# Attention B projects with stationary weight columns and passes query and key parts through DRAM; copies and expert loads in another order

### What does this kernel compute?

```python
x = x + attn_a(layernorm(x)); x = x + ffn(layernorm(x))
x = x + attn_b(layernorm(x)); x = x + ffn(layernorm(x))     # x is 8 x 512 x 256, float32
def attn_b(x, W_qkv, b_qkv, W_out, b_out, rel_bias):        # 16 heads of 16
    q, k, v = (x @ W_qkv + b_qkv).reshape(B, S, 3, 16, 16)[:, :, 0:3]
    scores = einsum('bihd,bjhd->bhij', q, k) / 4 + rel_bias[clip(i - j + 256, 0, 512)]
    return einsum('bhij,bjhd->bihd', softmax(scores), v).reshape(B, S, D) @ W_out + b_out
def ffn(x, ...):                                            # 1 shared expert, 2 of 8 routed
    shared = silu(x @ Ws1) * (x @ Ws3) @ Ws2
    routed = einsum('tef,efd,te->td', silu(x @ We1) * (x @ We3), We2, w)
    return (shared + routed) / 3
```

### What does the change do?

In attention B the weight columns become the stationary operand, so that queries and keys leave the projection already transposed (a chunk of 128 features by 128 tokens). GpSimd (in the prologue ScalarE and VectorE) splits them in two instructions of 512 elements; four transfers store the parts in DRAM, and four and eight transfers load the keys and the spread queries from there. The sixteen transposes and four copies per tile are gone. VectorE's copy of transposed exponentials stands in front of the bias addition of its block, ScalarE's copy a block sooner. The last tiles are unrolled, without work for tiles beyond the last. Loads at the start have another order, and the bias table comes in two parts. In both feed-forward layers an expert that replaces another is loaded in eight pieces, two under way at a time, and a residual addition moves from the front of one step to the end of the step ahead of it.

```diff
-        LAG = 5
-        PE_QK, PE_OUT, PE_XT, PE_WO, PE_OT, PE_V = 1, 3, 5, 6, 8, 10
-        PE_T = {10: 0, 12: 1, 13: 2, 15: 3}
-        PE_PV, ACT_O = 11, 12
-        ACT_OUT, ACT_XT = 2, 3
-        ACT_T = {9: 0, 12: 2, 14: 3}
-        DVE_STATS, DVE_QK, DVE_Y, DVE_O, DVE_V, DVE_T1 = 1, 3, 7, 8, 10, 13
+        PE_LAG, ACT_LAG, DVE_LAG = 5, 4, 6
+        PE_QK, PE_OUT, PE_WO, PE_XT, PE_V, PE_OT = (0, 3), 1, 5, 6, 9, 12
+        PE_PV, ACT_O = 11, 10
+        ACT_OUT, ACT_XT = 0, 6
+        DVE_STATS, DVE_QK, DVE_Y, DVE_V, DVE_O = 1, 3, 5, 9, 13
...
+            def store_parts(j, k):
+                wait(sp, hi_ready, j + 1)
+                wait(sp, lo_ready, j + 1)
+                for part in range(2):
+                    for half in range(2):
+                        sp.dma_start(hl_d[k % BODY, half, :, :, :, part, :].rearrange("n i d t -> (i d) n t"),
+                                     hl_T[half * 64:(half + 1) * 64, k % 4, part, :, :, :]
+                                     .rearrange("p m c t -> p (m c) t").bitcast(F32)).then_inc(hl_stored[k % 2], 16)
+            def load_k(j, k):
+                at = k % IB * P
+                wait_apart(sp, hl_stored[k % 2], 4 * own(j, k))
+                wait_apart(sp, k_moved[k % 2], 4 * own(j, k) - 64)
+                wait_apart(sp, s_done, 16 * (j - k % IB - IB))
+                for half in range(2):
+                    rows = hl_d[k % BODY, half, KD:2 * KD, :, :, :, :].rearrange("c i d b t -> (d b) (c i) t")
+                    for a in range(2):
+                        lo = half * 64 + a * 32
+                        sp.dma_start(k_T[lo:lo + 32, k // IB % 2, :, at:at + P].bitcast(F32), rows)\
+                            .then_inc(k_moved[k % 2], 16)
+            def load_q(j, k):
+                wait_apart(sp, s_done, 16 * (j - 1))
+                for half in range(2):
+                    for a in range(2):
+                        rows = hl_d[k % BODY, half, 0:KD, :, :, a, :].rearrange("c i d t -> d (c i) t")
+                        for b in range(2):
+                            lo = half * 64 + a * 32 + b
+                            sp.dma_start(q_apart[lo:lo + 32 - b:2, k % 2, half * 8:half * 8 + 8, :].bitcast(F32), rows)\
+                                .then_inc(q_moved[k % 2], 16)
...
             def step(i, k):
-                if not isinstance(i, int) or i + 1 < N:
-                    move_q(i + 1, k + 1)
-                load_x(i + AHEAD + 3, k + AHEAD + 3)
+                if to_come(i, 1):
+                    load_q(i + 1, k + 1)
+                if to_come(i, AHEAD + 3):
+                    load_x(i + AHEAD + 3, k + AHEAD + 3)
+                if not has(i, 1):
+                    for h in range(0, HEADS, 2):
+                        load_tables(h, True)
+                if to_come(i, AHEAD):
+                    store_parts(i + AHEAD, k + AHEAD)
+                    load_k(i + AHEAD, k + AHEAD)
...
+            def split(j, k):
+                wait(pool, qk_ready, j + 1)
+                wait_apart(pool, hl_stored[k % 2], 4 * own(j, k) - 128)
+                nc.gpsimd.tensor_scalar(hl_T[:, k % 4, 0, :, :, :].rearrange("p m c t -> p (m c) t"),
+                                        qk_T[:, k % 2, :, :], 1.0, None, ALU.mult).then_inc(hi_ready, 1)
+                wait(pool, hi_ready, j + 1)
+                nc.gpsimd.tensor_tensor(hl_T[:, k % 4, 1, :, :, :].rearrange("p m c t -> p (m c) t"),
+                                        qk_T[:, k % 2, :, :],
+                                        hl_T[:, k % 4, 0, :, :, :].rearrange("p m c t -> p (m c) t").bitcast(F32),
+                                        ALU.subtract).then_inc(lo_ready, 1)
...
+                    if (s - DVE_LAG) % 2 == 1 and has(16 * i + s, DVE_LAG):
+                        copy_et(i, s - DVE_LAG)
                     add_bias(i, k, s)
-                    if (s - LAG) % 2 == 0 and has(16 * i + s, LAG + 1):
-                        copy_et(i, s - LAG - 1)
...
+            def project_qk(j, k, m):
...
+                for n in range(m * KD, (m + 1) * KD):
+                    for c in range(KD):
+                        last = nc.tensor.matmul(chunk(QK(j), n), w_qkv[:, c, n * P:(n + 1) * P], xn_T[:, k % 2, c, :],
+                                                start=c == 0, stop=c == KD - 1)
+                if m == 1:
+                    last.then_inc(qk_ps, 1)
...
-            def transpose_parts(j, n):
...
-                load_expert(sp, e)
+                slot = ring[:, e % SLOTS, :].bitcast(F32)
+                for n in range(PIECES):
+                    if n > 1:
+                        sp.wait_ge(piece_loaded[n % 2], 16 * (PIECES // 2 * (e - SLOTS) + n // 2))
...
             for q in range(STEPS):
-                if q >= KF + LAG and q % KF == LAG:
-                    u = (q - LAG) // KF - 1
+                shared_hid(q)
+                if q + 1 >= KF + LAG and (q + 1) % KF == LAG:
+                    u = (q + 1 - LAG) // KF - 1
                     add_residual(GT * u)
                     add_residual(GT * u + 1)
-                shared_hid(q)
```

More of the change, by code:

```diff
@@ L763, in build_attention_b @@
         w_o = sb("w_o", [P, KD, D])
[L764 removed]
+        b_v = sb("b_v", [P, D])
+        b_cols = sb("b_cols", [P, 2 * KD])
         b_o = sb("b_o", [P, D])
@@ L773, in build_attention_b @@
         xn_T = sb("xn_T", [P, 2, KD, P])
-        qk = sb("qk", [P, 2 * D])
-        parts = sb("parts", [P, 2, HEADS, 4, DH])
-        q_T = sb("q_T", [P, HEADS // 2, SEQ], F32R)
+        qk_T = sb("qk_T", [P, 2, 2 * KD, P])
+        hl_T = sb("hl_T", [P, 4, 2, 2, KD, P], F32R)
         q_apart = sb("q_apart", [P, 2, HEADS, P], F32R)
@@ L810, in build_attention_b @@
         v_ps = sem("v_ps")
+        v_ready = sem("v_ready")
         qk_ready = sem("qk_ready")
-        v_ready = sem("v_ready")
         hi_ready = sem("hi_ready")
[L814 to L817, removed]
+        lo_ready = sem("lo_ready")
+        hl_stored = [sem(f"hl_stored{p}") for p in range(2)]
+        k_moved = [sem(f"k_moved{p}") for p in range(2)]
         q_cleared = sem("q_cleared")
@@ L844, in run, with to_come, at_most @@
                 step(k, k)
-            with eng.Fori(1, N // BODY) as u:
+            with eng.Fori(1, N // BODY - 1) as u:
                 for k in range(BODY):
                     step(BODY * u + k, k)
+            for k in range(BODY):
+                step(N - BODY + k, k)
+        def to_come(i, ahead):
+            return not isinstance(i, int) or i + ahead < N
+        def at_most(j):
+            return min(j, N) if isinstance(j, int) else j
         def has(i, back):
             return not isinstance(i, int) or i >= back
-        LAG = 5
-        PE_QK, PE_OUT, PE_XT, PE_WO, PE_OT, PE_V = 1, 3, 5, 6, 8, 10
-        PE_T = {10: 0, 12: 1, 13: 2, 15: 3}
-        PE_PV, ACT_O = 11, 12
-        ACT_OUT, ACT_XT = 2, 3
-        ACT_T = {9: 0, 12: 2, 14: 3}
-        DVE_STATS, DVE_QK, DVE_Y, DVE_O, DVE_V, DVE_T1 = 1, 3, 7, 8, 10, 13
+        PE_LAG, ACT_LAG, DVE_LAG = 5, 4, 6
[3 more added lines that the diff above has]
+        DVE_STATS, DVE_QK, DVE_Y, DVE_V, DVE_O = 1, 3, 5, 9, 13
         def group_of(s, first):
@@ L872, in in_prologue, with chunk, place @@
             return isinstance(j, int) and j < AHEAD
[L874 to L892, removed]
+        def chunk(a, n):
+            return a[:, n * P:(n + 1) * P]
+        def place(h):
+            return h // 4 % 2 * 8 + h // 8 * 4 + h % 4
         def own(j, k):
             return 8 * (j - k % 2) + 16
+        skewed = ext_d[:, P - 1:P - 1 + P * (EXT - 1)].rearrange("h (p w) -> p h w", w=EXT - 1)
         @block.sync
@@ L900, in load_x @@
             def load_x(j, k):
-                tile = j % N if isinstance(j, int) else sp.snap(j % N, min_val=0, max_val=N - 1)
                 wait(sp, xn_ready, j - 1)
[L904 to L909, removed]
-                wait_apart(sp, s_done, 16 * (j - 1))
[L911 to L914, removed]
+                sp.dma_start(x_t[:, k % 2, :], x_in[bass.ts(j, P), :]).then_inc(x_loaded[k % 2], 16)
@@ new lines, in _ @@
+            load_x(0, 0)
+            sp.dma_start(b_cols[:], b_qkv_d[0:2 * D].rearrange("(n p) -> p n", p=P),
+                         allow_slow_non_contiguous=True).then_inc(wqk_loaded, 16)
+            sp.dma_start(w_qkv[:, :, 0:2 * D], W_qkv[:, 0:2 * D].rearrange("(k p) n -> p k n", p=P))\
+                .then_inc(wqk_loaded, 16)
+            load_x(1, 1)
+            sp.dma_start(w_qkv[:, :, 2 * D:3 * D], W_qkv[:, 2 * D:3 * D].rearrange("(k p) n -> p k n", p=P))\
+                .then_inc(wv_loaded, 16)
@@ new lines, in _ @@
+            sp.dma_start(b_v[:], b_qkv_d[2 * D:3 * D].partition_broadcast(P)).then_inc(wv_loaded, 16)
+            load_x(2, 2)
+            load_tables(0, False)
+            load_tables(2, False)
+            load_x(3, 3)
+            load_x(4, 4)
+            store_parts(0, 0)
+            load_x(5, 5)
```

(172 more changed lines are left out.)

116 lines of the change are left out of this document (53 added, 63 removed).

### What does the profiler show before the change?

One profiled execution on the slowest core, in us unless ns is written; L12 is line 12 of the kernel. 1 busy time (PEld: TensorE's weight loads), 2 busy tenths in 40 slices (PEclk: granted clock), 3 DMA queues, 4 the chain that ended last, 5 costly groups with the idle time before them and its releaser, 6 DMA issues. The chain is left out here.

```text
span 2400.4 us, 63509 instructions
## 1 busy us (share of the span) xinstructions
PE 2235.5 (93%) x17580; PEld 1761.8 (73%) x17581; DVE 1655.8 (69%) x4290; ACT 1356.4 (57%) x3083; POOL 1227.2 (51%) x1539
## 2 busy tenths in 40 slices
PE   7999999879999999957999999998997999999997
PEld 4555555369988888835777777777775999888886
DVE  7999999766754444536888887887885676544443
ACT  5999999754233223315777777777774533222222
POOL 5788888551635556654333433433333243555564
PEclk9999999989999999988999999999998999999999
DMA  4777777653545443333111111111113354444432
GB/s 126 186 194 193 186 193 192 155 175 114 174 112 134 121 103 55 55 101 115 45 44 47 38 44 42 44 44 38 48 44 95 116 170 168 105 102 108 100 55 42
DMA packets 229027, 253.38 MB, mean 106 GB/s; under 512 B 24322, under 2 KB 195074, under 8 KB 224706
## 3 DMA queue, kind: packets, MB, share of 16 engines
q1 hardware_dynamic: 196770, 194.58, 28.2%
q0 software_dynamic: 27264, 37.46, 9.6%
q10 hardware_dynamic: 4800, 18.88, 2.1%
HBM read 134.62 MB, written 82.41 MB: 90 GB/s over the span
## 5 line engine op out<-in xcount | busy, mean ns | idle before, releaser
L2392 PE MATMUL f_bank<-f_ring,f_late_r 128*128 x1704 | 459.1, 405 | 3.5 <-issue 3.5
L1153 DVE CUSTOM_DVE_ANT_0 ab_e_t<-ab_s,ab_toep 128x512 f32<-128x512 f32 x512 | 346.9, 688 | 130.7 <-PE ab_s L1307 129.9
L1063 ACT ACTIVATE ab_e_t<-ab_e_t,ab_neg_max 128x512 f32<-128x512 f32 x512 | 363.3, 721 | 23.1 <-DVE ab_neg_max L1153 22.5
L435 ACT ACTIVATE aa_e_t<-aa_s,aa_neg_max 128x512 f32<-128x512 f32 x512 | 349.8, 708 | 32.7 <-DVE aa_neg_max L512 32.1
L512 DVE TENSOR_REDUCE aa_neg_max<-aa_s 128x1 f32<-128x512 f32 x512 | 333.2, 677 | 20.6 <-PE aa_s L640 18.6
L2392 PEld LDWEIGHTS f_bank<-f_ring,f_late_r 128*128 128x128 f32 x1704 | 301.3, 189 | 60.1 <-issue 6.5
L1315 PE MATMUL ab_et<-ab_ident_r,ab_e_t 128*128 128x128 f32 x2048 | 319.2, 279 | 21.6 <-DVE ab_e_T L1163 19.1
L989 POOL TENSOR_SCALAR ab_parts<-ab_qk 128x512 fp32r<-128x512 f32 x68 | 100.6, 1497 | 446.1 <-DVE ab_qk L1131 446.0
L1315 PEld LDWEIGHTS ab_et<-ab_ident_r,ab_e_t 128*128 128x128 f32 x2048 | 231.3, 141 | 91.7 <-ACT ab_e_t L1063 41.8
L1928 ACT ACTIVATE f_gate<-f_bank 128x512 f32<-128x512 f32 x142 | 84.9, 598 | 356.8 <-PE f_bank L2392 356.8
L2213 DVE TENSOR_TENSOR f_hid_T_low<-f_bank,f_hid_T_high 128x512 fp32r<-128x512 f32 x142 | 98.2, 691 | 261.6 <-ACT f_hid_T_high L1939 261.6
(11 more groups left out here) (249 smaller groups left out, 4687.8 us busy)
## 6 DMA issues: line engine op xcount, KB each, us to landing
f_ring<-experts_up SPq DMA_DIRECT2D x10, 2048.0 KB, 8.2
ab_q_apart<-ab_q_T SPq DMA_DIRECT2D x66, 256.0 KB, 3.9
aa_k_T<-aa_qk_T SPq DMA_DIRECT2D x128, 128.0 KB, 2.5
experts_up<-aa_w_split SPq DMA_DIRECT2D x32, 512.0 KB, 3.4
f_ring<-experts_up ACTq DMA_DIRECT2D x6, 2048.0 KB, 8.7
f_ring<-experts_down SPq DMA_DIRECT2D x10, 1024.0 KB, 11.0
token_rows<-f_xn_all SPq DMA_DIRECT2D x16, 518.0 KB, 9.2
aa_w_raw<-in_L_ffn_We SPq DMA_DIRECT2D x32, 256.0 KB, 2.7
```

The costliest lines, as they stand in the source:

```text
L435: nc.scalar.activation(e_t[:, g, e, :], S[e][:], ACT.Exp, bias=shift, scale=-1.0, accum_out=den[:, g, e:e + 1]).then_inc(exp_done, 1)
L1063: nc.scalar.activation(e_t[:, q, :], e_t[:, q, :], ACT.Exp, bias=neg_max[:, q:q + 1], scale=-1.0)\
L1153: nc.vector.tensor_tensor_reduce(out=e_t[:, s % 8, :], in0=S[(k * 16 + s) % 3][:], in1=toep[:, s, at:at + SEQ], scale=1.0, scalar=3.0e38, ...
L2392: last = nc.tensor.matmul(bank[:], x_T_parts[x_part][:, p, k, :], ring[:, slot, up_weights(k, w_part, col)], start=x_part + w_part + k == ...
```

### How fast was the old version?

| | |
|---|---|
| median of 3 runs | 2405.22 us (2400.92 to 2405.32) |
| profiled execution, own time | 2402.14 us |
| its span | 2400.4 us |
| mean granted TensorE clock | 0.973 |
| TensorE busy | 2235.5 us, 93% |
| VectorE busy | 1655.8 us, 69% |
| ScalarE busy | 1356.4 us, 57% |
| GpSimd busy | 1227.2 us, 51% |

### What happened to the run time?

The edit saved 4.0% of the run time.

The changed kernel takes 2307.32 us (median of 4 runs, 2302.28 to 2313.18) against 2403.07 us in the same comparison, a ratio of 0.9604 with a 95% interval of 0.9577 to 0.9631: 95.7 us less. The forecast was 2340 us with a range of 2308 to 2376; the direction was right, the time lies just under the range, and the gain is half as large again as the 65 us that were expected.

What follows compares the result with a forecast made beforehand. TensorE was taken to set attention B's pace; 56 us from loop tiles plus 20 from the last four steps, cut from 76 to 57, with perhaps 4 each from prologue and feed-forward, made about 65: 2340 us, range 2308 to 2376.

Steps and rivals of the forecast that it cites:

- TensorE sets the pace; 2.0 us of transposes are removed per tile: Attention B: TensorE, busy 58.7 of 60 us, sets the pace; sixteen transposes fewer save 2.0 us in 28 loop tiles, 56 us.
- Give up a quarter, since VectorE will be waited for more often: Attention B: VectorE keeps about 18 us of work in a tile of 20.4, so of 76 us saved 57 are left.
- The projection at equal price: Attention B: with weights stationary, sixteen 128-column instructions at 0.126 us take 2.0 us per tile, unchanged from 1.96.
- The last four steps without needless projections: End of attention B: no projecting, splitting and transposing of unused tiles, 2.0 + 2.0 + 1.0 us each, 20 us together.
- The prologue: Before attention B's loop: loses GpSimd's splits but gains a longer chain of transfers; perhaps 4 us saved.
- The feed-forward layers: Both feed-forward stages: loading in pieces may give 4 us in two stages.
- The way to the other side, transfers too late for the scores: Attention B: 1.5 MB per tile through DRAM comes late, 3 us waiting per tile, 28 us added, 2433 us; chance slower 0.09.

### Why was the prediction right in direction and too small?

**The main cause.** In attention B before, two limits stood at nearly the same height, and the change moved both. One was TensorE's own work: with nothing changed but VectorE's copy of transposed exponentials put in front of the bias addition, TensorE went to 59.44 busy us of 60 and the time of a tile of 128 tokens from about 21.9 only to 21.4 us. The other was a closed loop: TensorE's transposes of exponentials, the next score, its bias addition on VectorE, VectorE's copy out of the transposes' bank, and transposes again. With the transposes of query and key parts gone but the copy put back behind the addition, the tile stayed at 21.7 to 22.6 us although TensorE was busy for only 54.20 of 60 us. In the tile each alone is worth 0.5 us or nothing, both together 2.0 us; of the 94.2 us by which the span shrank, 73.7 lie in attention B's tiles. Ratios to the kernel before, and the tile:

| VectorE's copy | parts transposed on TensorE | weights stationary, no transposes (and the rest of the change) |
|---|---|---|
| behind the addition | 1, tile 21.7 to 22.0 us | 0.9904 (0.9886 to 0.9921), tile 21.7 to 22.6 us |
| in front | 0.9934 (0.9913 to 0.9956), tile 21.4 us | 0.9604 (0.9577 to 0.9631), tile 19.9 us |

The right column's ratios also hold what the change does elsewhere. In its upper cell tiles 0 to 27 took 624.0 us, against 623.0 before, so the 0.0096 gained there lies outside these tiles. GpSimd's halved split and the other moved places of the schedule were not put back one by one; that cell has them all and shows that without VectorE's copy in front they bring a loop tile nothing.

**"TensorE sets the pace; 2.0 us of transposes are removed per tile" was right, but incomplete.** The loop tile lost 2.0 us, and with the projection issued twice, which gives TensorE 2.14 us per tile and no other engine anything, it went back from 19.9 to 21.7 us (ratio 0.9801). But TensorE at 58.7 of 60 us had been taken for the only limit. The wait of its transposes for VectorE's copy was only 16.5 of 600 us before, so that row looks harmless; it grew to 35.8 of 500 us with the transposes of parts gone and the copy behind. Here a second limit just under the first showed as little waiting. The prediction gave the moved copies no term at all.

**"Give up a quarter, since VectorE will be waited for more often" was the step that failed.** The prediction had worked out 76 us for attention B, 2.0 us in each of tiles 0 to 27 and 20 us in the last four, and kept 57. Measured are 57.9 us in tiles 0 to 27 and 15.8 in the last four, 73.7 together; an undisturbed tile gave up nothing. After the change TensorE is busy for 60.00 of 60 us, and its transposes wait 0.4 of 500 us for VectorE. The reason given was also wrong in kind: with the new order, how busy VectorE is didn't matter. One copy of 128x512 more on VectorE and three more on ScalarE per tile left the tile at 19.9 us (ratio 0.9637, with VectorE at 53.99 and ScalarE at 51.55 of 60); the place of one copy in VectorE's order, at the same amount of work, cost 72 us, with an uncertainty of 8 (0.9904 against 0.9604). Had the order stayed as it was, VectorE would have been waited for, and the quarter would have been far too little. That 57.9 comes so near to the 56 us worked out for tiles 0 to 27 is in part luck: 7.2 of it come from a turn of the loop that is gone (see below), and tile 0 took 22.2 us instead of 20.2.

**The projection at equal price: nearly.** Expected were 2.0 us per tile for sixteen 128-column instructions, from transposes of that size; 2.14 us was measured, against 1.96 before.

**The last four steps without needless projections: right in kind.** 20 us were expected, 15.8 came: three of these tiles went from about 22 to 17.6 us, 4.4 us for the 5 us that were taken off TensorE, and the last from 19.8 to 17.0 us between its first and last bias addition. About half of the 4.4 us rests on VectorE's copy too: with the copy back behind the addition the three took 19.9 us.

**The prologue: right in number, by luck.** Expected were 4 us, from GpSimd's splits falling away against a longer chain of transfers; 3.7 were measured. But the part from the first transposes of normalised tokens to the first bias addition, where splits and transfers stand, grew from 40.0 to 41.6 us, with the first score's wait at 21.14 us instead of 8.15. The 5.3 us gained lie ahead of it (25.7 to 20.4 us), where the new order of the loads asks for the tokens first; no run put that order back, and it had no term.

**The feed-forward layers: mis-sized.** 4 us were expected. The stretches shortened by 7.8 us for the first layer and 9.0 us from attention B's end on, which holds the second; with both layers put back as they were the kernel took 14 us more (uncertainty 8), of which its timeline shows 5.2 in the first stretch and 3.9 in the last. So the edits brought about twice the 4 us or more, and the rest of the 16.8 stays open. In the first layer's timeline the routed part begins 3.4 us earlier (676.73 instead of 680.15 us) and takes 4.4 us less, so the moved addition and the pieces may both share in it; this was read from the trace, and neither edit was run apart.

**The way to the other side, transfers too late for the scores, did not come.** The transfers' share rose from 0.14 to 0.40, and no wait of the scores for queries or keys shows from 1180 to 1680 us.

By terms: the quarter took off 19 us too many, and the stretches of the feed-forward layers were put 12.8 too low and tiles 0 to 27 1.9 too low; the last four steps were put 4.2 too high and the prologue 0.3. That is the step from 65 to 94 us in the profiled spans.

The Trainium skill, page "Perfetto Trace Analysis", section "Engine Utilization", says that in a well-optimised kernel at least one engine should come near full use. The traces here agree: in the changed kernel with the copy put back behind the addition no engine passed 54.20 of 60 us, and moving that one copy brought TensorE to 60.00.

### What carries over to other kernels?

When an engine is 98% busy, don't take it for the only limit: follow one buffer around (the write into a bank, the reader's place in its own engine's order, the next write), add the round up from the timeline, and set it beside the period. An engine whose instructions run in the order written, as VectorE's copy and addition did here, should empty a shared bank before it takes up work that has just become ready, above all when that work waits for the engine that wants the bank. Removing work from the busy engine pays only as far down as the next such round, so change both, and test each alone and both together.

### What was unexpected of the hardware?

Each turn of the loop over eight tiles came with a gap on TensorE and a lower clock behind it. The kernel before, in order of time (TensorE's rows):

```profile
1453.77 0.79 PE L1307 MATMUL ab_s<-ab_k_T,ab_q_apart 128*128 128x512 f32 x1 [3.77 <-issue]
```

and after:

```profile
1415.74 0.72 PE L1314 MATMUL ab_s<-ab_k_T,ab_q_apart 128*128 128x512 f32 x1 [3.55 <-issue]
```

The 60 us around them, before and after (busy us of TensorE, of its weight loads, of VectorE, ScalarE and GpSimd, then the granted clock, the transfers' share and GB/s):

```profile
1440.00:1500.00 60.00, 54.32 (x613) 43.90 (x612) 45.48 (x119) 43.39 (x84) 18.89 (x20) 0.97 0.15 41
...
1360.00:1420.00 60.00, 56.26 (x659) 47.85 (x658) 48.03 (x129) 43.07 (x83) 15.44 (x18) 0.97 0.40 102
```

TensorE stands still for 3.55 and 3.77 us (4.12 at the second turn of the kernel before) with nothing to wait for that the profile shows; the score that follows takes 0.72 to 0.79 us instead of 0.48. The granted clock of these 60 us is 0.97, against 1.00 (the upper level, 2.4 GHz) in the undisturbed stages, so it stood at the lower level for a part of them, right after the idle time. The two tiles at the turn take 24.2 + 21.3 us after, 5.7 more than two others. Before there were two turns; now the last eight tiles are unrolled, only one is left, and leaving the loop costs nothing that shows (20.1 and 19.9 us). That is about 7.2 of the 57.9 us that tiles 0 to 27 gained (26.6 + 24.6 us at the second turn before, two tiles of 22.0 otherwise), which stood in no term of the prediction. The Trainium skill, page "Runtime: NRT & Kernel Launch", section "Instruction fetch mechanics", says that a taken branch whose target isn't in the current window forces a fetch of instructions before the engine can go on; the place and kind of the gap agree with it, but no run here separated the fetch from other causes.

Nineteen transfers per tile where there had been five, sixteen of them through DRAM, cost the loop tiles nothing that shows: the whole kernel moves 305448 packets instead of 229027, and the share of 0.40 in the loop lay behind a TensorE that was busy for 60.00 of 60 us.
